# Page loop of a mixture-of-experts layer: registers loaded eight at a time, and a matmul that reads its weights where they lie

## The chip, the cores and the metric

One core of a Trainium2 chip runs the whole kernel. The metric is the device time of one execution in microseconds. Engines are named as in the profile: PE is TensorE (PEld its weight load), DVE VectorE, ACT ScalarE, POOL GpSimd, SP SyncE; a "q" behind a name is that engine's sequencer.

## The reference

A token mixer, a differential attention and a mixture of experts, over 4 x 513 tokens of 256 features. The change lies in the experts alone. With `xf` the normalised tokens (2052 x 256), `relu2(v)` = max(v, 0) squared, and `combine` the weights of the 8 experts of 64 that the router picks for each token:

```
def body(acc, ew):
    wu, wd, c = ew                      # 256x128, 128x256, 2052
    return (acc + c[:, None] * (relu2(xf @ wu) @ wd), None)
routed, _ = jax.lax.scan(body, jnp.zeros_like(xf), (up_w, down_w, combine.T))
shared = relu2(xf @ shared_up_w) @ shared_down_w
return (routed + shared).reshape(B, S, Hd)
```

## The kernel before

The first part (lines up to 1063) does mixer and attention for the four batches. The second part (from line 1077) does the experts. It keeps all expert weights in SBUF, in `wres`: 64 blocks of `WC` = 512 columns, of which the first `DC * I` = 256 hold the up matrix and the last 256 the down matrix. Half of them (`early_in`) are loaded ahead, the other half (`late_in`) once the page loop starts.

The router sorts token rows into **pages** of 128 rows that all go to one expert; there are `PAGES` = 192. GpSimd scatters the rows to `x_pages` in DRAM (L1310). VectorE works out which expert owns each page, and writes the 192 numbers to `table` (L1633), one row of integers.

Then the **page loop** runs, 24 bodies of `UB` = 8 pages, each engine with its own program, tied by semaphores. For page i:

- SP loads its 128 rows into buffer i mod 8 (`load_rows`, L1231), once the scatter of page i-8 has landed (`y_out`), since that scatter reads its row numbers from this buffer.
- PE transposes it (`turn_rows`, L1785), DVE takes the transposed page out of PSUM (`take_x`, L1639), PE multiplies by the up matrix (`up`, L1792).
- ACT takes the relu out of PSUM (`rectify`, L1387), DVE squares it (`square`, L1644), PE multiplies by the down matrix (`down`, L1798), ACT copies the result to `y` (`take_y`, L1391), which has 4 buffers.
- POOL scatters the 128 rows of `y` to `y_rows` in DRAM (L1317).

The weights of a page reach PE through `wst`, 4 buffers of 512 columns: ACT reads the page's expert from `table` into a register and copies the block of `wres` (`stage`, L1380 to L1383), three pages ahead.

The order on an engine is the order of the code. In a body, ACT does for each page `take_y(i-1)`, `stage(i+3)`, `rectify(i+1)`; PE does `turn_rows(i+2)`, `up(i+1)`, `down(i)`; DVE does `take_x(i+2)`, one `combine`, `square(i+1)`. Body 0 and the last are written out, those between are a loop on the engine.

From body 12 on, SP reads back one tile of sums a body (`load_sums`, L1248, 1 MB), after the eight page loads, and DVE adds it up (`combine`, L1653), one step a page; in body k the loads wait for the scatters of body k-1. After the loop the last five tiles are read and added, and ACT stores the output.

Of the kernel before, what the change touches and what calls it, by code (L numbers as in the profile page):

```python
# [6 lines left out]
ALU = mybir.AluOpType  # L7
# [4 lines left out]
I32 = mybir.dt.int32  # L12
# [15 lines left out]
def vit_layer(nc, x, cls_tok, W0, W1, Wo, Wq1, Wq2, Wk1, Wk2, Wv, Wc, lq1, lk1, lq2, lk2,  # L28
              router_w, correction_bias, up_w, down_w, shared_up_w, shared_down_w, out):
    B, S, D, E = x.shape  # L30
    P = 128
    T = S + 1
    DC = D // P
# [15 lines left out]
    NX = up_w.shape[0]  # L49
    I = up_w.shape[2]  # L50
# [16 lines left out]
    PAGES = (TOPK * N + (P - 1) * NX + NX - TOPK) // P  # L67
# [15 lines left out]
    with ExitStack() as ctx:  # L83
        def sb(name, shape, dt=F32):
            return ctx.enter_context(nc.sbuf_tensor(name, shape, dt))
# [4 lines left out]
        ps = ctx.enter_context(nc.psum_tensor("ps", [P, 8, 512], F32))  # L90
# [986 lines left out]
    UB = 8  # L1077
    NB = NTI // UB
    WB = 4
    HALF = NB // 2  # L1080
    IDW = D
    WC = DC * I + D
# [3 lines left out]
    with ExitStack() as ctx:  # L1086
# [6 lines left out]
        ps = ctx.enter_context(nc.psum_tensor("ps2", [P, 8, 512], F32))  # L1093

        wres = sb("wres", [P, NX * WC])
# [44 lines left out]
        ended = sb("ended", [PAGES // 2, NG2 * NX])  # L1140
        e_col = sb("e_col", [PAGES // 2, 2])
        e_all = sb("e_all", [1, PAGES], I32)
        table = sb("table", [1, PAGES], I32)
        hsh = sb("hsh", [P, NS, XT * P])
        hid = sb("hid", [P, 2, P])
        yb = work[:, 0:TOPK * D]
# [4 lines left out]
        used = UB * XW + 2 * D  # L1151
        y = over_x2t[:, used:used + WB * D].rearrange("p (u n) -> p u n", u=WB)
        r = over_x2t[:, used + WB * D:used + WB * D + 2 * P].rearrange("p (u n) -> p u n", u=2)
        wst = hsh
        XB = 3
        IN_LOOP = NTI // 2 // UB
        LATE = NX - 32
# [10 lines left out]
        w_of = wres[:, :].rearrange("p (e n) -> p e n", n=WC)  # L1168
# [153 lines left out]
        def _(act):  # L1322
# [48 lines left out]
            for g in range(B + 1):  # L1371
                a, z = groups[g]
# [4 lines left out]
                for t in range(a + 1, z):  # L1377
                    copies(t)

            def stage(i, u):  # L1380
                e = act.value_load(table[0:1, bass.ds(i, 1)], min_val=0, max_val=NX - 1)
                nc.scalar.copy(wst[:, u, :], w_of[:, bass.ds(e, 1), :].rearrange("p a n -> p (a n)")  # L1382
                               ).then_inc(wst_sb, 1)  # L1383

            def rectify(i, u):
                act.wait_ge(up_ps, i + 1)
                nc.scalar.activation(r[:, u % 2, :], ps[:, 2 + u % 2, 0:P], ACT.Relu).then_inc(relu_sb, 1)  # L1387

            def take_y(i, u):
                act.wait_ge(down_ps, i + 1)  # L1390
                nc.scalar.copy(y[:, u % WB, :], ps[:, 4 + u % 2, 0:D]).then_inc(y_sb, 1)  # L1391

            def body(k, first, last):
                for u in range(UB):
                    i = k * UB + u
                    if not first or u >= 1:
                        if not first or u >= WB + 1:
                            act.wait_ge(y_out[(u - 1 - WB) % UB], k * 16 + (16 if u >= WB + 1 else 0))
                        take_y(i - 1, (u - 1) % UB)
                    if not last or u + 3 < UB:  # L1400
                        stage(i + 3, (u + 3) % WB)
                    if not first or u >= 1:
                        act.wait_ge(hid_sb, i)
                    if not last or u + 1 < UB:
                        rectify(i + 1, u + 1)

            act.wait_ge(table_sb, 1)
            act.wait_ge(sdown_ps, NT)
            act.wait_ge(early_in, 16 * 2 * (LATE // 8))
            for i in range(3):  # L1410
                stage(i, i)
            rectify(0, 0)
            body(0, True, False)
            with act.Fori(1, LATE // UB - 1) as k:
                body(k, False, False)
# [14 lines left out]
        def _(dve):  # L1430
            nc.vector.memset(mv[:, :, :], 1.0).then_inc(clear_sb, 1)
            nc.vector.memset(have[:, 0, :], 0.0).then_inc(clear_sb, 1)
            nc.vector.memset(score[:, :, XT, :], 1.0).then_inc(clear_sb, 1)
            nc.vector.memset(lastp[:, :], 0.0)
            nc.vector.memset(one_row[:, :], 1.0)

            def stats(g):
# [35 lines left out]
            def link(ins):  # L1473

                step[0] += 1
                ins.then_inc(route, 1)
                dve.wait_ge(route, step[0])
# [137 lines left out]
            for g in range(NG2):  # L1615
# [7 lines left out]
                if g == NG2 - 1:  # L1623
                    for k in range(2):
                        last = nc.vector.tensor_scalar(ended[:, :], ends[0:PAGES // 2, :, :].rearrange("p g e -> p (g e)"),
                                                       page_no[:, k:k + 1], 0.0, ALU.is_le, ALU.add,
                                                       accum_out=e_col[:, k:k + 1])
# [2 lines left out]
                    last.then_inc(ecol_sb, 1)  # L1630
            dve.wait_ge(table_ps, 1)
            link(nc.vector.tensor_copy(e_all[:, :], ps[0:1, BT, 0:PAGES]))
            nc.vector.tensor_scalar(table[:, :], e_all[:, :], NX - 1, None, ALU.bitwise_and).then_inc(table_sb, 1)  # L1633
            for g in (NG2 - 1, NG2):
                add_shared(g)

# [47 lines left out]
        def _(pe):  # L1684
            pe.wait_ge(pool_c2, 7)
            pe.wait_ge(w_in, 2 * 16)
            for c in range(DC):
                last = nc.tensor.transpose(ps[:, 7, c * NX:(c + 1) * NX], rw_raw[0:NX, c * P:(c + 1) * P],
                                           ident[0:NX, 0:NX])
# [83 lines left out]
            for k in range(2):  # L1773
                last = nc.tensor.matmul(ps[0:1, BT, PAGES // 2 * k:PAGES // 2 * (k + 1)], e_col[:, k:k + 1],
                                        ident[0:PAGES // 2, 0:PAGES // 2], start=True, stop=True)
# [6 lines left out]
            def turn_rows(i, u, uses):  # L1782
                pe.wait_ge(xg_in[u], uses)
                for c in range(DC):
                    last = nc.tensor.transpose(ps[:, u % 2, P * c:P * (c + 1)], xg[:, u, c:D:DC], ident[:, :])  # L1785
                last.then_inc(xt_ps, 1)

            def up(i, u):
                pe.wait_ge(xgt_sb, i + 1)
                pe.wait_ge(wst_sb, i + 1)  # L1790
                for c in range(DC):
                    last = nc.tensor.matmul(ps[:, 2 + u % 2, 0:P], wst[:, u % WB, I * c:I * (c + 1)],  # L1792
                                            xgt[:, u % 2, c, :], start=(c == 0), stop=(c == DC - 1))
                last.then_inc(up_ps, 1)

            def down(i, u):
                pe.wait_ge(hid_sb, i + 1)
                nc.tensor.matmul(ps[:, 4 + u % 2, 0:D], hid[:, u % 2, :], wst[:, u % WB, DC * I:WC], start=True,  # L1798
                                 stop=True).then_inc(down_ps, 1)

            def body(k, first, last):
                for u in range(UB):
                    i = k * UB + u
                    pe.wait_ge(xgt_sb, i + 1)
                    if not last or u + 2 < UB:
                        turn_rows(i + 2, (u + 2) % UB, k * 16 + 16 * ((u + 2) // UB + 1))
                    if not last or u + 1 < UB:
                        if not first or u >= 1:
                            pe.wait_ge(relu_sb, i)
                        up(i + 1, (u + 1) % UB)  # L1810
                    if not first or u >= 2:
                        pe.wait_ge(y_sb, i - 1)
                    down(i, u)

            turn_rows(0, 0, 16)
            turn_rows(1, 1, 16)
            up(0, 0)
            body(0, True, False)
            with pe.Fori(1, NB - 1) as k:
                body(k, False, False)  # L1820
            body(NB - 1, False, True)


# [27 lines left out]
```

## Time and profile before

| | us |
|---|---|
| median of 3 runs | 1535.39 |
| lowest, highest | 1531.48, 1538.13 |
| the profiled execution's own time | 1542.45 |
| its span | 1540.5 |
| PE busy | 1209.7 (79%) |
| DVE busy | 921.9 (60%) |
| ACT busy | 760.2 (49%) |
| POOL busy | 422.8 (27%) |

Durations below come from the one profiled execution. Shares of busy time are means over stages with different limits: POOL is busy for 27% of the span, and in the page loop for more than half of it. In the rows, a time ahead of a line is its start in us from the start of the span, and a bracket holds the engine's idle time just before it and what ended that.

### The profile page before, as it was taken

How to read it: one execution, taken by the hardware profiler on the slowest of the kernel's cores; microseconds unless marked ns; L12 is line 12 of the kernel's file. 1: busy time of each engine (PE TensorE's matmuls, PEld its weight loads, DVE VectorE, ACT ScalarE, POOL GpSimd, SP SyncE). 2: the span in 40 equal slices, each digit the busy share in tenths (PEclk: the TensorE clock that was granted, in tenths of full speed). 3: DMA queues.
4: the chain of work that ended last, by engine and by line, in shares of the span. 5: the costliest groups of instructions: out<-in, count | busy, mean ns of one | idle time of the engine just before them, and what ended most of it. 6: DMA issues, size and time to landing. Idle time of an engine off the chain costs nothing. (4 is left out here: it accounts for less than half of the span.)

```text
span 1540.5 us, 23811 instructions
## 1 busy us (share of the span) xinstructions
PE 1209.7 (79%) x6408; PEld 923.9 (60%) x6408; DVE 921.9 (60%) x2560; ACT 760.2 (49%) x2127; POOL 422.8 (27%) x436
## 2 busy tenths in 40 slices
PE   6889989899999899988898994754153499978771
PEld 5556776666776677776666773533132387766661
DVE  4347775665767566767559772888801144456667
ACT  2156554465545474546456651243131377766671
POOL 0000110101111101111102111177775276655551
PEclk9889978898969898969899766587676799999996
DMA  9893000002000000000000003822224755666555
GB/s 219 272 351 128 22 8 1 1 1 69 11 5 1 2 15 1 15 1 1 1 14 1 1 1 104 267 98 109 106 109 137 235 166 177 181 219 188 188 164 195
DMA packets 121336, 145.78 MB, mean 95 GB/s; under 512 B 28922, under 2 KB 108417, under 8 KB 119182
## 3 DMA queue, kind: packets, MB, share of 16 engines
q1 hardware_dynamic: 103306, 107.74, 23.1%
q0 software_dynamic: 15616, 34.72, 6.2%
q10 hardware_dynamic: 2312, 2.10, 0.4%
q8 instruction: 45, 0.74, 0.2%
q14 instruction: 57, 0.47, 0.1%
HBM read 76.78 MB, written 76.07 MB: 99 GB/s over the span
## 5 line engine op out<-in xcount | busy, mean ns | idle before, releaser
L521 ACT ACTIVATE pr<-ps,negm 128x128 f32<-128x128 f32 (+3 forms) x512 | 265.7, 525 | 197.2 <-DVE negm L765 195.8
L765 DVE TENSOR_REDUCE negm<-ps 128x2 f32<-128x256 f32 (+3 forms) x256 | 209.5, 820 | 103.9 <-PE ps L998 103.6
L1317 POOL DMA_INDIRECT y_rows<-x2t x192 | 190.2, 991 | 142.1 <-ACT x2t L1391 74.1
L390 POOL TENSOR_TENSOR ysq<-y 128x512 f32<-128x512 f32 (+1 forms) x20 | 20.8, 1038 | 757.6 <-DVE y L715 757.6
L1023 PEld LDWEIGHTS ps<-v,att_t 128*128 128x128 f32 x1280 | 198.5, 220 | 47.1 <-issue 34.6
L1023 PE MATMUL ps<-v,att_t 128*128 128x32 f32 x1280 | 198.2, 290 | 19.2 <-DVE yraw L697 15.3
L996 PE MATMUL ps<-k,q 128*128 128x128 f32 (+3 forms) x512 | 194.8, 440 | 12.8 <-ACT q L474 4.9
L1310 POOL DMA_INDIRECT x_pages<-wres,slot x136 | 131.5, 967 | 66.2 <-issue 36.5
L1382 ACT COPY hsh<-wres 128x512 f32 x192 | 118.8, 619 | 62.6 <-issue 60.0
L1008 PE MATMUL ps<-ident,pr 128*128 128x128 f32 x640 | 133.5, 311 | 17.1 <-DVE pr L776 17.1
L1798 PE MATMUL ps<-hsh,hid 128*128 128x256 f32 x384 | 129.9, 421 | 16.4 <-DVE hid L1644 12.6
L776 DVE SCALAR_TENSOR_TENSOR pr<-pr,coef 128x128 f32<-128x128 f32 (+3 forms) x256 | 139.3, 545 | 2.3
L1785 PE MATMUL ps<-ident,x2t 128*128 128x128 f32 x384 | 81.9, 297 | 69.7 <-DMA x2t<-x_pages 69.5
L996 PEld LDWEIGHTS ps<-k,q 128*128 128x128 f32 x512 | 112.1, 221 | 38.2 <-issue 20.2
L1639 DVE COPY x2t<-ps 128x256 f32<-128x256 f32 x192 | 80.8, 421 | 81.9 <-PE ps L1785 78.6
L1785 PEld LDWEIGHTS ps<-ident,x2t 128*128 128x128 f32 x384 | 72.3, 199 | 94.5 <-issue 55.0
L998 PE MATMUL ps<-causal,identb 128*128 128x128 bf16 x512 | 123.8, 247 | 0.0
L1792 PE MATMUL ps<-x2t,hsh 128*128 128x128 f32 x768 | 123.0, 285 | 0.1
L1644 DVE TENSOR_TENSOR hid<-x2t 128x128 f32<-128x128 f32 x192 | 56.2, 293 | 106.5 <-ACT x2t L1387 98.5
L1008 PEld LDWEIGHTS ps<-ident,pr 128*128 128x128 f32 x640 | 96.5, 185 | 21.6 <-DVE pr L776 21.1
L1792 PEld LDWEIGHTS ps<-x2t,hsh 128*128 128x128 f32 x768 | 107.8, 203 | 0.6 <-DVE x2t L1639 0.5
L521 ACT ACTIVATION_READ_ACCUMULATOR pr<-ps,negm 128x1 f32 x512 | 101.5, 198 | 0.0
(267 smaller groups left out, 2069.6 us busy)
## 6 DMA issues: line engine op xcount, KB each, us to landing
x_pages<-empty_row SPq DMA_DIRECT2D x8, 3264.0 KB, 25.4
x2t<-x_pages SPq DMA_DIRECT2D x192, 128.5 KB
xraw<-in_x_dram SPq DMA_DIRECT2D x4, 2048.0 KB, 9.2
wres<-in_L_ffn_up_w_dram SPq DMA_DIRECT2D x8, 1024.0 KB, 11.9
wres<-in_L_ffn_down_w_dram SPq DMA_DIRECT2D x8, 1024.0 KB, 12.2
wsh<-y_rows SPq DMA_DIRECT2D x6, 1024.0 KB, 5.3
work<-y_rows SPq DMA_DIRECT2D x6, 1024.0 KB
wres<-y_rows SPq DMA_DIRECT2D x4, 1024.0 KB, 9.0
```

The source lines that it names most:

```text
L521: e = nc.scalar.activation(pr[:, n % 2, m, po[i]:po[i] + nk], score_view(i)[:, m, :], ACT.Exp, bias=negm[:, n % 2, i, m:m + 1], accum_out= ...
L765: nc.vector.tensor_reduce(negm[:, n % 2, i, :], score_view(i), AX_X, ALU.max, negate=True).then_inc(max_sb, 1)
L776: nc.vector.scalar_tensor_tensor(out=pr[:, n % 2, 0, cut], in0=pr[:, n % 2, 1, cut], scalar=coef[:, n % 2, i:i + 1], in1=pr[:, n % 2, 0, cut],
L996: nc.tensor.matmul(dst[:, m, :], q4[:, n % 2, m, P * i:P * (i + 1)], k4[:, n % 2, 0:nk], start=True, stop=False)
L998: last = nc.tensor.matmul(dst[:, m, P * i:nk], identb[:, :], causal[:, :], start=False, stop=True)
L1008: last = nc.tensor.transpose(ps[:, TP + c % 2, P * j:P * (j + 1)], pr[:, n % 2, 0, po[i] + P * j:po[i] + P * (j + 1)], ident[:, :])
L1023: last = nc.tensor.matmul(ps[:, YB, VD * i:VD * (i + 1)], att_t[:, po[i] + P * j:po[i] + P * (j + 1)], v[:, j, VD * n:VD * (n + 1)], start ...
L1310: nc.gpsimd.indirect_dma_start(xs[:, :], bass.IndirectOffsetOnAxis(slot[0:m, t, j:j + 1].bitcast(U32), 0), xc[0:m, k, j, :], None).then_in ...
L1317: nc.gpsimd.indirect_dma_start(ys[:, :], bass.IndirectOffsetOnAxis(xg[:, u, IDW:IDW + 1].bitcast(U32), 0), y[:, i % WB, :], None, bounds_c ...
L1785: last = nc.tensor.transpose(ps[:, u % 2, P * c:P * (c + 1)], xg[:, u, c:D:DC], ident[:, :])
L1792: last = nc.tensor.matmul(ps[:, 2 + u % 2, 0:P], wst[:, u % WB, I * c:I * (c + 1)], xgt[:, u % 2, c, :], start=(c == 0), stop=(c == DC - 1))
L1798: nc.tensor.matmul(ps[:, 4 + u % 2, 0:D], hid[:, u % 2, :], wst[:, u % WB, DC * I:WC], start=True, stop=True).then_inc(down_ps, 1)
```

## The change

- `table` gets one entry ahead and some behind, is set to zero first, and holds the expert's number times `WC`, the column offset in `wres`, in place of the number.
- ACT loads the offsets of the pages that a body will stage, eight in one instruction, at the head of the body; the three pages ahead of body 0 have a load of their own. The runtime check of the value's bounds goes.
- `stage` copies 256 columns, the up matrix alone. `wst` stays at 4 buffers.
- PE loads eight offsets too, at the head of its body, and `down` reads the down matrix from `wres` at a register's offset.
- PE now waits for the expert weights itself: for the early ones ahead of the loop, for the late ones ahead of body 4, for which its loop is cut in two.

```diff
-        table = sb("table", [1, PAGES], I32)
+        table = sb("table", [1, PAGES + UB], I32)
...
-        wst = hsh
+        wst = hsh[:, :, 0:DC * I]
...
-            def stage(i, u):
-                e = act.value_load(table[0:1, bass.ds(i, 1)], min_val=0, max_val=NX - 1)
-                nc.scalar.copy(wst[:, u, :], w_of[:, bass.ds(e, 1), :].rearrange("p a n -> p (a n)")
-                               ).then_inc(wst_sb, 1)
+            def offsets(i, n):
+                _, at = nc.values_load_multi_w_load_instructions(
+                    table[0:1, bass.ds(i + 1, n)], engines=(mybir.EngineType.Activation,), min_val=0,
+                    max_val=(NX - 1) * WC, skip_runtime_bounds_check_because="the table holds a number below 64 times WC")
+                return at
+
+            def stage(at, u):
+                nc.scalar.copy(wst[:, u, :], wres[:, bass.ds(at, DC * I)]).then_inc(wst_sb, 1)
...
             def body(k, first, last):
+                at = offsets(k * UB + 3, UB - 3 if last else UB)
                 for u in range(UB):
...
                     if not last or u + 3 < UB:
-                        stage(i + 3, (u + 3) % WB)
+                        stage(at[u], (u + 3) % WB)
...
+            at = offsets(0, 3)
             for i in range(3):
-                stage(i, i)
+                stage(at[i], i)
...
+            nc.vector.memset(table[:, :], 0)
...
-            nc.vector.tensor_scalar(table[:, :], e_all[:, :], NX - 1, None, ALU.bitwise_and).then_inc(table_sb, 1)
+            link(nc.vector.tensor_scalar(e_all[:, :], e_all[:, :], NX - 1, None, ALU.bitwise_and))
+            nc.vector.tensor_scalar(table[:, 1:PAGES + 1], e_all[:, :], WC, None, ALU.mult).then_inc(table_sb, 1)
...
-            def down(i, u):
+            def down(i, u, at):
                 pe.wait_ge(hid_sb, i + 1)
-                nc.tensor.matmul(ps[:, 4 + u % 2, 0:D], hid[:, u % 2, :], wst[:, u % WB, DC * I:WC], start=True,
-                                 stop=True).then_inc(down_ps, 1)
+                nc.tensor.matmul(ps[:, 4 + u % 2, 0:D], hid[:, u % 2, :], wres[:, bass.ds(at + DC * I, D)],
+                                 start=True, stop=True).then_inc(down_ps, 1)
 
             def body(k, first, last):
+                at = offsets(k * UB, UB)
                 for u in range(UB):
...
+            pe.wait_ge(early_in, 16 * 2 * (LATE // 8))
             turn_rows(0, 0, 16)
...
-            with pe.Fori(1, NB - 1) as k:
+            with pe.Fori(1, LATE // UB) as k:
+                body(k, False, False)
+            pe.wait_ge(late_in, 16 * 2 * ((NX - LATE) // 8))
+            with pe.Fori(LATE // UB, NB - 1) as k:
                 body(k, False, False)
```

How it moves instructions. Here is ACT at the head of the loop's body before (the y copy, the stage, the relu, the next y copy); ISA is a register operation of the sequencer, TENSOR_LOAD the register load:

```order
L1391 COPY x2t<-ps 128x256 [waits down_ps]
L1381 ISA
L1381 TENSOR_LOAD table
L1381 ISA x2
L1382 ISA
L1382 COPY hsh<-wres 128x512
L1386 REGISTER_ALU [waits hid_sb2]
L1387 ACTIVATE x2t<-ps 128x128 [waits up_ps]
```

and the same place now (the y copy is L1395, the stage L1387, the relu L1391):

```order
L1423 ISA
L1381 TENSOR_LOAD table
L1403 REGISTER_ALU
L1395 COPY x2t<-ps 128x256 [waits down_ps,y_out3]
L1387 ISA
L1387 COPY hsh<-wres 128x256
L1390 REGISTER_ALU [waits hid_sb2]
L1391 ACTIVATE x2t<-ps 128x128 [waits up_ps]
```

The load has gone from behind every y copy to ahead of the body's first one, where it is followed by that copy's waits.

PE at the head of its body before (the transposes, the up matmul, the down matmul):

```order
L1783 ISA [waits xgt_sb]
L1785 MATMUL ps<-ident,x2t 128x128 [waits xg_in2]
L1785 MATMUL ps<-ident,x2t 128x128
L1789 REGISTER_ALU [waits relu_sb]
L1792 MATMUL ps<-x2t,hsh 128x128 [waits wst_sb,xgt_sb]
L1792 MATMUL ps<-x2t,hsh 128x128
L1812 REGISTER_ALU
L1798 MATMUL ps<-hsh,hid 128x256 [waits hid_sb2,y_sb2]
```

and now:

```order
L1805 TENSOR_LOAD table
L1791 ISA [waits xgt_sb]
L1793 MATMUL ps<-ident,x2t 128x128 [waits xg_in2]
L1793 MATMUL ps<-ident,x2t 128x128
L1797 REGISTER_ALU [waits relu_sb]
L1800 MATMUL ps<-x2t,hsh 128x128 [waits wst_sb,xgt_sb]
L1800 MATMUL ps<-x2t,hsh 128x128
L1827 REGISTER_ALU
L1812 ISA [waits hid_sb2,y_sb2]
L1812 MATMUL ps<-wres,hid 128x256
```

A load stands ahead of the body's first transposes, and ahead of each down matmul a register operation, which has taken over the matmul's waits for `hid` and `y`.

## Rows read from the trace of the kernel before

**Rows 1.** The page's first line, and PE's transposes (L1785): first and last start.

```profile
span 1540.5 us, 23811 instructions
...
L1785 PE MATMUL ps<-ident,x2t x384: 272/280/489, 1182.8 to 1504.4; 128*128 128x128 f32 x192
```

**Rows 2.** Groups from 1100 to 1540 us: busy us, mean ns | idle before, releasers.

```profile
L1382 ACT COPY hsh<-wres 128x512 f32 x192 | 118.8, 619 | 62.6 <-issue 60.0
L1391 ACT COPY x2t<-ps 128x256 f32<-128x256 f32 x192 | 70.8, 369 | 28.6 <-DMA y_rows<-x2t 16.2 <-PE ps L1798 9.9
L1387 ACT ACTIVATE x2t<-ps 128x128 f32<-128x128 f32 x192 | 52.3, 272 | 49.3 <-PE ps L1792 48.5
```

**Rows 3.** Timeline of ACT from 1236 to 1240 us: one page of the first half.

```profile
1238.26 0.37 ACT L1391 COPY x2t<-ps 128x256 f32<-128x256 f32 x1
1238.98 0.62 ACT L1382 COPY hsh<-wres 128x512 f32 x1 [0.34 <-issue]
1239.50 0.27 ACT L1387 ACTIVATE x2t<-ps 128x128 f32<-128x128 f32 x1
1239.67 0.37 ACT L1391 COPY x2t<-ps 128x256 f32<-128x256 f32 x1
```

**Rows 4.** Timelines of POOL from 1230 to 1242 us and from 1335 to 1341 us.

```profile
1239.40 0.98 POOL L1317 DMA_INDIRECT y_rows<-x2t  x1 [0.43 <-issue]
...
1338.20 0.98 POOL L1317 DMA_INDIRECT y_rows<-x2t  x1 [0.30 <-issue]
1339.49 0.98 POOL L1317 DMA_INDIRECT y_rows<-x2t  x1 [0.30 <-issue]
```

**Rows 5.** Timeline of PE from 1444.5 to 1447.5 us: transposes of two pages.

```profile
1445.05 0.39 PE L1785 MATMUL ps<-ident,x2t 128*128 128x128 f32 x2
...
1446.20 0.39 PE L1785 MATMUL ps<-ident,x2t 128*128 128x128 f32 x2
```

**Rows 6.** Time to landing of the scatters (L1317, 1250 to 1340 us), of the sums (L1248).

```profile
DMA to landing us min/median/max: 2.2/2.5/3.0
...
DMA to landing us min/median/max: 4.9/5.4/12.0
```

**Rows 7.** Pieces of the chain that ended last: start, us, what.

```profile
1224.87 2.05 DMA x2t<-x_pages
...
1468.16 2.17 DMA x2t<-x_pages
...
1470.47 0.48 PE ps L1785 x2
...
1475.82 5.11 DMA y_rows<-x2t
```

**Rows 8.** Timeline of SP's queue: four of the twelve sums.

```profile
1348.37 0.44 SPq L1248 DMA_DIRECT2D wsh<-y_rows  x1
...
1463.01 0.43 SPq L1248 DMA_DIRECT2D wsh<-y_rows  x1
...
1475.74 0.43 SPq L1248 DMA_DIRECT2D work<-y_rows  x1
...
1501.60 0.44 SPq L1248 DMA_DIRECT2D work<-y_rows  x1
```

**Rows 9.** Instructions on `table`, and ACT's register operations at L1382 and L1417: ns min/median/max, first and last start.

```profile
L1381 ACTq TENSOR_LOAD <-table x192: 272/283/741, 1158.3 to 1503.5; - x192
L1633 DVE TENSOR_SCALAR table<-e_all x1: 247/247/247, 1119.4 to 1119.4; 1x192 int32<-1x192 int32 x1
...
L1382 ACTq FUSED_REGOPS  x192: 46/46/51, 1159.3 to 1504.0; - x192
...
L1417 ACTq MOVE  x1: 38/38/38, 1242.0 to 1242.0; - x1
```

**Rows 10.** Timeline of ACT from 1471 to 1473 us: relu and y copy at a body's head.

```profile
1471.49 0.28 ACT L1387 ACTIVATE x2t<-ps 128x128 f32<-128x128 f32 x1 [0.27 <-PE ps L1792]
1471.86 0.37 ACT L1391 COPY x2t<-ps 128x256 f32<-128x256 f32 x1
```

More of the change, by code:

```diff
@@ L1794, in up, with offsets @@
                 last.then_inc(up_ps, 1)
-            def down(i, u):
+            def offsets(i, n):
+                _, at = nc.values_load_multi_w_load_instructions(
+                    table[0:1, bass.ds(i + 1, n)], engines=(mybir.EngineType.PE,), min_val=0,
+                    max_val=(NX - 1) * WC, skip_runtime_bounds_check_because="the table holds a number below 64 times WC")
+                return at
+            def down(i, u, at):
                 pe.wait_ge(hid_sb, i + 1)
-                nc.tensor.matmul(ps[:, 4 + u % 2, 0:D], hid[:, u % 2, :], wst[:, u % WB, DC * I:WC], start=True,
-                                 stop=True).then_inc(down_ps, 1)
+                nc.tensor.matmul(ps[:, 4 + u % 2, 0:D], hid[:, u % 2, :], wres[:, bass.ds(at + DC * I, D)],
+                                 start=True, stop=True).then_inc(down_ps, 1)
             def body(k, first, last):
+                at = offsets(k * UB, UB)
                 for u in range(UB):
@@ L1812, in body @@
                         pe.wait_ge(y_sb, i - 1)
-                    down(i, u)
+                    down(i, u, at[u])
+            pe.wait_ge(early_in, 16 * 2 * (LATE // 8))
             turn_rows(0, 0, 16)
```

## The prediction

> **What bounds the kernel now.** I read the table of engines first, then the groups of instructions of the last 440 us, then the waits there, then the timelines of single pages, then the chain that ended last. The change touches only the page loop (192 pages in 24 bodies of 8; its transposes run from 1182.8 to 1504.4 us of a span of 1540.5 us [rows 1]); the attention part ahead of it is the same program. I call ScalarE's three operations of a page the stage (L1382, 512 columns), the relu (L1387) and the y copy (L1391).
>
> In pages 8 to 95 ScalarE sets the pace. Per page it has 0.619 + 0.369 + 0.272 = 1.26 us of work [rows 2]; in the timeline the three follow one another with overlaps of about 0.1 us, and the one hole, 0.34 us, stands ahead of the stage and is released by nothing but issue [rows 3]: the register load and its arithmetic on ScalarE's sequencer. y copy to y copy is 1.41 us. GpSimd looks as regular, but it follows: its scatter starts 0.77 us after the end of the y copy [rows 3, 4]. When it is behind, its scatters start 1.29 us apart [rows 4]; that is its floor. TensorE, when it waits for nothing, does a page in 1.15 us [rows 5]. So the order of limits is ScalarE 1.405, GpSimd 1.29, TensorE 1.15.
>
> In pages 96 to 191 the reading of sums (L1248, 1 MB) joins in once a body. It takes 5.4 us to land [rows 6], delays the scatters in flight (5.11 us, against 2.5 us in the first half [rows 6, 7]) and is followed by a page load of 2.17 us, one page of TensorE, a y copy, a scatter and its landing, on which SP waits before the next sum. Worked out: 5.15 (issue of the sum to the late landing) + 2.17 + 0.14 + 1.02 (first transpose to start of the relu) + 0.37 (relu to y copy) + 1.15 (copy and the wait to the scatter) + 2.6 + 0.14 = 12.7 us; the rows of SP show 12.73 us between two sums, and 13.93 us as the mean of 11 intervals [rows 7, 8]. ScalarE's pace is hardly in this chain.
>
> **The change part by part.** *The stage* moves 256 columns, not 512. A copy of 256 columns takes 0.369 us [rows 2], so 0.25 us a page goes from ScalarE. *The single load* goes: 0.283 us of load plus register arithmetic [rows 9], of which 0.34 us shows as the hole. ScalarE's page becomes about 1.405 - 0.25 - 0.34 = 0.8 us; it stops being the limit and GpSimd's 1.29 us is next.
>
> *The load of eight registers* is the unknown; call it s. It stands at the head of each body, on ScalarE between the relu of page 8k and the y copy of page 8k-1, on TensorE ahead of the transposes of page 8k+2. Behind it on ScalarE's queue is the y copy, and behind that the scatter, its landing, SP's next page load and the sum. The nearest row is the load of one register, 0.283 us [rows 9]. Below: 0.28, if width is free. Above: 8 x 0.283 = 2.3 us. I take 0.55: one load and seven more registers at the price of a register move, 0.038 us [rows 9], because the row is for one instruction and the added registers are no added instructions. The row in favour of the upper end is the same one: the load is seven times as long as a move, so most of it is the read, and nothing in this trace shows whether eight reads overlap. The Trainium skill (Runtime: NRT & Kernel Launch, Instruction fetch mechanics) says of the register loads from HBM at a launch that a TENSOR_LOAD costs about 200 ns per register, even in bulk; by it the eight would be an estimate of 1.6 us and the kernel about 14 us slower, not faster. The trace has no load of more than one register; its 0.283 us for one fits either.
>
> *First half, 11 bodies.* Now 8 x 1.405 = 11.25 us each. GpSimd's floor is 8 x 1.29 = 10.32. The round trip of a page buffer is the other floor. From the scatter of page 8k+1 to that of page 8k+7: landing 2.5 [rows 6], load 2.05 [rows 7], 0.15 to the transposes, 1.02 to the relu [rows 7, 10], 0.25 for the end of the loop (relu to y copy takes 0.37 now with the branch inside it, so this is at most 0.37), s, 1.14 for the y copy and the wait to the scatter; with two more scatters at 1.29 it is 9.7 + s. At s = 0.55 that is 10.25, just under GpSimd's floor. Gain 11 x 0.93 = **10.2 us**.
>
> *Second half, 12 bodies.* The y copy of page 8k-1 waits for the down matmul 0.37 us after the relu starts; behind the load it starts after 0.25 + 0.05 + s. That exposes s - 0.07 = 0.48 us a body, 12 x 0.48 = 5.8 us lost. The new register operation ahead of each down matmul carries its waits (0.046 us, as the one ahead of the stage [rows 9]), once a body on the chain: 0.6 us lost. Against it, about ten of the bodies take over 12.73 us and have several pages at ScalarE's or TensorE's pace in them; I give them 0.5 us each, 5 us. Net **1.4 us lost** (bounds: 8 gained, if all come down to the floor plus the load; 22 lost at s = 2.3).
>
> *Edits at nothing.* DVE's memset and one more operation on the table: the table is written at 1119.4 us [rows 9], and the first page's rows are transposed at 1182.8 us [rows 1]; 63 us of cover, and without it 0.25 us. TensorE's waits for the early experts and, ahead of body 4, for the late ones: ScalarE had passed the same waits by its first load at 1158.3 us and its second loop's start at 1242.0 us [rows 9], both ahead of TensorE's place for them. TensorE's load itself: it has 8 x (1.29 - 1.15) = 1.1 us a body to spare, and it falls beside ScalarE's. Reading the second weight matrix in place is the same 256 columns for TensorE. Should TensorE's load go uncovered, it is s - 1.1 us a body.
>
> **Sum.** -10.2 + 1.4 = -8.8 us. The profiled execution took 1542.45 us, so it would take 1533.6; the median of the three runs shown is 1535.39, 7 us under the profiled one, and by the same difference I forecast **1526.6 us**. If nothing else moves, its own range is 1519 to 1534.
>
> **Rivals.** *A. Each register costs what the read costs.* s = 8 x (0.283 - 0.046) = 1.9. For it: the length of the single load against other register operations [rows 9]. Against: nothing but that it is one instruction. Place: the head of ScalarE's body. First half: 9.7 + 1.9 = 11.6 against 11.25, 3.8 us lost; second half 12 x 1.83 + 0.6 - 5 = 17.6 lost. Together 21.4 slower, **1556.8 us**. It decides from s = 0.97 (no gain left) and is over 0.5% slower from s = 1.3. The skill's rule named above is this rival with 0.2 us a register: an estimate of 1550 us.
>
> *B. A load of about 1 us.* The gain of the first half, 11 x 0.56 = 6.2, is given back in the second, 12 x 0.93 + 0.6 - 5 = 6.8: **1536 us**. For it: the sum is small against the chain of transfers, and every path from one body to the next has the load in it.
>
> *C. The second half gains too.* Its intervals are 12.73 us at the least and 13.93 in the mean [rows 8], and a faster ScalarE and TensorE may bring all to 12.7 + 0.48 = 13.2 against 13.93: 8 us gained in place of 1.4 lost, **1517 us**. Against: sums of 5.4 us, landings and page loads make up the chain there, and none of them changes.
>
> *D. The change does less than it says:* the order of the instructions shows one load a body on each engine and the stage at 256 columns, so only its price is open; no chance of its own.
>
> **How the numbers follow.** My forecast has 0.42: of it 0.33 over 0.5% faster and 0.09 within (0.5% is 7.7 us, about what a measurement of this kernel can tell from no change). A has 0.35, slower. B 0.15: 0.13 within, 0.02 faster. C 0.08, faster. So faster 0.43, same 0.22, slower 0.35. The range goes from C's 1517 to A's 1557; a load near the upper bound and a gain beyond C's are left out, less than 2 in 10.
>
> **What would show it.** The duration of the eight-register TENSOR_LOAD on ScalarE and TensorE: 0.5 us as forecast, near 1.0 for B, 1.6 to 2.3 for A. Scatter to scatter in pages 8 to 95: 1.29 to 1.31 us as forecast; 1.45 and a hole ahead of the y copy at the head of each body for A. The stage at 0.37 us and no hole ahead of it in every case. SP's sums 13 to 14 us apart as forecast, over 15 for A, 13.2 throughout for C. I am wrong in the mechanism if ScalarE still sets the pace between heads of bodies, or if TensorE does with over 1.29 us a page.

## The result, and the profile after

| | before | after |
|---|---|---|
| median of 4 runs each, us | 1536.76 (1531.48 to 1540.85) | 1575.33 (1574.86 to 1579.46) |
| profiled execution, us | 1542.45 | 1575.72 |
| its span, us | 1540.5 | 1574.0 |
| scatter of page 8 to scatter of page 96, us | 124.6 | 149.4 |
| scatter of page 96 to the last scatter, us | 164.0 | 172.6 |

The ratio is 1.0264, 95% interval 1.0224 to 1.0304: slower. Ratios here and below are of runs in the faster of the chip's two states, and are not the quotients of the medians beside them. The span grew by 33.5 us, and the two stretches of the page loop hold it: 24.8 us in pages 8 to 96, which were to gain 10.2, and 8.6 us behind them, which were to lose 1.4. (Both are read from the starts of L1317 in POOL's timeline. The scatter of page 8 starts at 1222.1 us before and at 1222.5 after, and 29.5 to 29.8 us follow the last scatter in both.)

The page's first line, and the loads from `table` (ns min/median/max, first and last start), which answer to [rows 1, 9]:

```profile
span 1574.0 us, 23327 instructions
...
L1381 ACTq TENSOR_LOAD <-table x25: 540/551/955, 1158.9 to 1529.8; - x25
L1805 PEldq TENSOR_LOAD <-table x24: 1933/2108/2313, 1184.4 to 1529.8; - x24
```

ScalarE's load of eight takes 0.551 us (median), just what the prediction took. TensorE's load of the same eight words takes 2.108 us. The groups from 1100 to 1574 us, beside [rows 2]:

```profile
L1317 POOL DMA_INDIRECT y_rows<-x2t x192 | 191.9, 999 | 174.0 <-ACT x2t L1395 135.7 <-issue 38.2
L1793 PE MATMUL ps<-ident,x2t 128*128 128x128 f32 x384 | 88.1, 316 | 114.8 <-DMA x2t<-x_pages 70.5 <-issue 44.3
L1387 ACT COPY hsh<-wres 128x256 f32 x192 | 78.2, 408 | 5.2 <-issue 5.2
```

The stage is shorter (0.408 us, not the 0.369 forecast from a copy out of PSUM) and the hole ahead of it is gone, from 62.6 us in all to 5.2. ScalarE has ceased to be the limit, as forecast. But ahead of TensorE's transposes stand 44.3 us of idle time that end in nothing but issue. It falls at 24 places, one a body, with 0.84 to 2.30 us at each. Here is one, in the timeline of PE from 1296 to 1305 us:

```profile
1297.17 0.48 PE L1793 MATMUL ps<-ident,x2t 128*128 128x128 f32 x2 [0.57 <-DMA x2t<-x_pages]
1297.48 0.61 PE L1800 MATMUL ps<-x2t,hsh 128*128 128x128 f32 x4
1297.93 0.60 PE L1812 MATMUL ps<-wres,hid 128*128 x2
1300.64 0.70 PE L1793 MATMUL ps<-ident,x2t 128*128 128x128 f32 x2 [2.11 <-issue]
1301.13 1.06 PE L1800 MATMUL ps<-x2t,hsh 128*128 128x128 f32 x4
1301.98 1.06 PE L1812 MATMUL ps<-wres,hid 128*128 x2
```

The array runs dry for 2.11 us, and then the same matmuls take 0.70, 1.06 and 1.06 us in place of 0.48, 0.61 and 0.60. The windows show the clock beside it (PEclk, the first figure behind POOL's, is the granted clock):

```profile
core 0: us, PE busy (x) PEld busy (x) DVE busy (x) ACT busy (x) POOL busy (x), PEclk, DMA share, GB/s
1298.60:1300.60 2.00, 0.00 (x0) 0.00 (x0) 0.23 (x1) 0.68 (x2) 0.91 (x2) 0.96 0.74 230
1300.60:1303.80 3.20, 3.16 (x13) 2.88 (x14) 1.01 (x3) 0.95 (x3) 0.97 (x1) 0.50 0.46 141
1303.80:1311.00 7.20, 6.81 (x46) 6.18 (x46) 4.00 (x12) 5.28 (x18) 5.00 (x5) 1.00 0.41 122
```

Behind the idle 2 us the granted clock is 0.50, the 1.2 GHz level, for 3.2 us. The chain that ended last passes through both (start, us, what):

```profile
1291.98 2.68 DMA y_rows<-x2t
...
1294.86 2.17 DMA x2t<-x_pages
...
1297.17 0.48 PE ps L1793 x2
1297.65 0.45 PE ps L1800 x4
1298.09 0.43 PE ps L1812 x2
1298.53 2.11 issue
1300.64 0.70 PE ps L1793 x2
1301.33 0.85 PE ps L1800 x4
1302.19 0.87 PE ps L1812 x2
...
1303.08 0.38 ACT x2t L1395
...
1304.22 0.89 POOL y_rows L1317
...
1305.82 2.58 DMA y_rows<-x2t
```

This is the round trip of a page buffer: landing of a scatter, load of the next page, matmuls, y copy, scatter, landing. The load adds 2.11 us to it once a body, and the page behind it takes 0.70 + 0.85 + 0.87 = 2.42 us in place of 1.36. Together 3.17 us a body. The bodies of the first half take 149.4 / 11 = 13.6 us, where 10.3 were forecast: 3.3 us more. That this is so near 3.17 is chance: the runs below put 2.4 us of it on the load of eight, and the rest is there without that load (runs 1 and 4).

### The profile page after: what moved, and what is told of

Its sections match the earlier page's. It is cut to its first block and busy times, and to the rows that moved or that the text cites. A ratio compares the mean times of both kernels' runs of the same rounds, so it can differ in the third digit from the quotient of the medians.

```text
span 1574.0 us, 23327 instructions
## 1 busy us (share of the span) xinstructions
PE 1212.6 (77%) x6408; PEld 935.8 (59%) x6409; DVE 929.9 (59%) x2562; ACT 722.6 (46%) x2127; POOL 424.9 (27%) x436
## 5 line engine op out<-in xcount | busy, mean ns | idle before, releaser
L1317 POOL DMA_INDIRECT y_rows<-x2t x192 | 191.9, 999 | 174.0 <-ACT x2t L1395 135.7
L1023 PEld LDWEIGHTS ps<-v,att_t 128*128 128x128 f32 x1280 | 201.7, 223 | 44.6 <-issue 33.2
L1793 PE MATMUL ps<-ident,x2t 128*128 128x128 f32 x384 | 88.1, 316 | 114.8 <-DMA x2t<-x_pages 70.5
L1812 PE MATMUL ps<-wres,hid 128*128 x384 | 132.9, 431 | 0.7 <-DVE hid L1652 0.7
L1800 PE MATMUL ps<-x2t,hsh 128*128 128x128 f32 x768 | 133.1, 302 | 0.1
L998 PE MATMUL ps<-causal,identb 128*128 128x128 bf16 x512 | 124.6, 248 | 0.0
L1800 PEld LDWEIGHTS ps<-x2t,hsh 128*128 128x128 f32 x768 | 118.2, 220 | 0.6 <-DVE x2t L1647 0.5
L1395 ACT COPY x2t<-ps 128x256 f32<-128x256 f32 x192 | 71.4, 372 | 82.8 <-PE ps L1812 64.4
L1391 ACT ACTIVATE x2t<-ps 128x128 f32<-128x128 f32 x192 | 53.3, 277 | 121.9 <-PE ps L1800 121.3
```

Of the source, the lines that this page charges most:

```text
L998: last = nc.tensor.matmul(dst[:, m, P * i:nk], identb[:, :], causal[:, :], start=False, stop=True)
L1023: last = nc.tensor.matmul(ps[:, YB, VD * i:VD * (i + 1)], att_t[:, po[i] + P * j:po[i] + P * (j + 1)], v[:, j, VD * n:VD * (n + 1)], start ...
L1317: nc.gpsimd.indirect_dma_start(ys[:, :], bass.IndirectOffsetOnAxis(xg[:, u, IDW:IDW + 1].bitcast(U32), 0), y[:, i % WB, :], None, bounds_c ...
L1812: nc.tensor.matmul(ps[:, 4 + u % 2, 0:D], hid[:, u % 2, :], wres[:, bass.ds(at + DC * I, D)], start=True, stop=True).then_inc(down_ps, 1)
```

## The experiments

Theory T: TensorE's load costs the time, by its length of 2.1 us at one go and by the clock behind it. Rival R: ScalarE's load at the head of its body, ahead of the y copy, costs it. Beside runs 1 to 4 the kernel before took 1535.53 us (28 runs, 1526.0 to 1550.65); ratios are to the kernel before on the same chip. "First half" and "second half" are the two stretches of the table above, each from one profiled execution.

**1. ScalarE's part alone.** TensorE's part goes back to what it was, and with it the stage of 512 columns.

```diff
-        wst = hsh[:, :, 0:DC * I]
+        wst = hsh
...
-                nc.scalar.copy(wst[:, u, :], wres[:, bass.ds(at, DC * I)]).then_inc(wst_sb, 1)
+                nc.scalar.copy(wst[:, u, :], wres[:, bass.ds(at, WC)]).then_inc(wst_sb, 1)
...
-                nc.tensor.matmul(ps[:, 4 + u % 2, 0:D], hid[:, u % 2, :], wres[:, bass.ds(at + DC * I, D)],
+                nc.tensor.matmul(ps[:, 4 + u % 2, 0:D], hid[:, u % 2, :], wst[:, u % WB, DC * I:WC],
...
-                at = offsets(k * UB, UB)
...
-                    down(i, u, at[u])
+                    down(i, u, None)
```

> The change on ScalarE alone: eight registers per load at the head of ScalarE's body, but the stage copies 512 columns again and TensorE loads no register, its down matmul reads the staged copy. Theory 1 (all of the loss comes from TensorE's load, ScalarE's part does what was forecast): 1526 to 1533 us, scatters 1.29 to 1.31 us apart in pages 8 to 95, ScalarE's load 0.55 us. Rival (ScalarE's load at the head of the body costs as much as it saves, in the half with the sums above all): 1536 us or more, SP's sums over 14.4 us apart.

Measured: 1546.02 us, ratio 1.0060 (1.0022 to 1.0097). The first half takes 124.1 us, half a microsecond less than before; the second 171.8, which is 7.8 more, with the sums 14.7 us apart. So theory 1 missed, and both marks of its rival came: ScalarE's part does not give the gain that was forecast for it. Of the change's 2.6% at most 0.6% is here.

The first half shows where its gain went. Means over its eleven bodies: most scatters start 1.29 to 1.32 us apart, GpSimd's floor, but two intervals of each body take 1.53 and 1.96 us. From the scatter of page 8k+1 to that of page 8k+7 it is 8.71 us, where the working of the prediction has 7.66 (9.7 + s, less two scatters at 1.29). In the body whose first and last of these starts are shown, it is 8.20:

```profile
1281.65 0.99 POOL L1317 DMA_INDIRECT y_rows<-x2t  x1 [0.30 <-issue]
...
1289.85 0.98 POOL L1317 DMA_INDIRECT y_rows<-x2t  x1 [0.74 <-ACT x2t L1395]
```

**2. The same, with ScalarE's load behind the body's first y copy.**

```diff
-                at = offsets(k * UB + 3, UB - 3 if last else UB)
...
                         take_y(i - 1, (u - 1) % UB)
+                    if u == 0:
+                        at = offsets(k * UB + 3, UB - 3 if last else UB)
```

> As the run with ScalarE's part alone, but the load stands behind the body's first y copy, not ahead of it. If the head of the body exposes s - 0.07 = 0.48 us in each of the 12 bodies with sums, this is 4 to 6 us faster than the load at the head; if that exposure isn't there, the two are within 2 us.

Measured: 1537.18 us, ratio 0.9996 (0.9960 to 1.0033). The first half takes 118.1 us, 6.5 less than before: ScalarE's part gives the first half a gain once nothing waits behind the load. How much is uncertain: the same code took 121.3 us there in run 8 and 121.0 in run 10, so 3 to 6 us. The second half takes 168.7, 4.7 more. Run 2 is 8.8 us faster than run 1 by the medians, but the intervals of the two ratios just overlap, and run 7 finds nothing for the same move. In the second half, for which the prediction had put the exposure of the load at 0.48 us a body, the two differ by 3.1 us, 0.26 a body. So R, if it is real, is small: it can't be the 2.6%.

**3. TensorE loads four at a time, twice a body.** All else is the changed kernel.

```diff
-                at = offsets(k * UB, UB)
                 for u in range(UB):
                     i = k * UB + u
+                    if u % 4 == 0:
+                        at = offsets(k * UB + u, 4)
...
-                    down(i, u, at[u])
+                    down(i, u, at[u % 4])
```

> The changed kernel with TensorE's load cut into two of four registers, ahead of pages 0 and 4 of a body. Theory 1 (TensorE pays about 0.26 us for each register): each load 1.0 to 1.1 us, the same sum of load time as before, in two smaller pieces that hide better: 1550 to 1570 us. Rival (TensorE pays about 2 us for a load of whatever width): each load 2.0 to 2.1 us, 24 x 2 us and more on top: over 1600 us.

Measured: 1545.65 us, ratio 1.0067 (1.0019 to 1.0115). Its load, its timeline of PE behind one load, and the window of that stretch:

```profile
L1805 PEldq TENSOR_LOAD <-table x48: 997/1018/1382, 1183.4 to 1511.9; - x48
```

```profile
1290.00 0.50 PE L1793 MATMUL ps<-ident,x2t 128*128 128x128 f32 x2 [1.11 <-issue]
1290.34 0.62 PE L1800 MATMUL ps<-x2t,hsh 128*128 128x128 f32 x4
1290.79 0.60 PE L1812 MATMUL ps<-wres,hid 128*128 x2
```

```profile
1240.00:1300.00 60.00, 50.40 (x325) 43.35 (x324) 28.90 (x81) 37.65 (x123) 40.28 (x41) 1.00 0.54 164
```

The load takes what theory 1 said, and the time is 4 us below its range. Two loads of 1.018 us make 2.04 us a body, as much as one of 2.108, and three quarters of the loss is gone. The array still runs dry for 1.11 us here and for 0.65 us at the other load of this body (1295.58 us), but the granted clock is 1.00 from 1240 to 1300 us; in the changed kernel it is 0.89 in the same window. So the length of one stop counts more than the sum. The stops are not free: the first half takes 131.5 us, 9.0 more than in run 4, and the second 168.4, 3.0 less.

**4. TensorE loads one at a time, behind the up matmul of each page.**

```diff
-                at = offsets(k * UB, UB)
...
+                    at = offsets(i, 1)
...
-                    down(i, u, at[u])
+                    down(i, u, at[0])
```

> The changed kernel with TensorE loading one register a page, behind the up matmul of the next page and ahead of the wait for the squared page. Theory 1 (0.26 us a register): each load 0.3 to 0.5 us, it runs while the array works on the transposes and the up matmul queued ahead of it, and the loop comes down to GpSimd's 1.29 us a page: 1522 to 1535 us, faster than before. Rival (2 us a load of any width): a page takes over 3 us, 1800 us or more.

Measured: 1545.52 us, ratio 1.0053 (1.0014 to 1.0092), in the interval of run 1. The load takes what theory 1 said, but the kernel is not faster than before, and bodies of the first half take 11.1 us, not 10.3.

```profile
L1805 PEldq TENSOR_LOAD <-table x192: 295/303/703, 1186.4 to 1510.8; - x192
```

This is the cleanest test of T, since it differs from the changed kernel in the width and place of TensorE's loads and in nothing else. The sum of load time is no smaller, 2.4 us a body against 2.1, and the first half falls from 149.4 to 122.5 us, 2.4 us a body; the second from 172.6 to 171.4. Beside run 1 the loads cost nothing that shows, but here the stage is shorter too, and runs 7 and 11 find a cost. At a load the weight loads of TensorE wait 0.16 to 0.42 us or not at all, in their timeline from 1290 to 1300 us, of which this is one:

```profile
1291.61 0.30 PEld L1812 LDWEIGHTS ps<-wres,hid 128*128 128x128 f32 x2 [0.16 <-issue]
```

There the rest of the 0.303 us lies beside matmuls already queued.

**5. TensorE's part alone**: its load of eight, the down matmul in place, the stage of 256 columns. ScalarE loads one offset a page.

```diff
-                at = offsets(k * UB + 3, UB - 3 if last else UB)
...
-                        stage(at[u], (u + 3) % WB)
+                        stage(offsets(i + 3, 1)[0], (u + 3) % WB)
```

> TensorE's part of the change alone: the down matmul in place with eight registers a load on TensorE, and the stage at 256 columns, but ScalarE loads one register a page behind each y copy, as before. If TensorE's load of 2.1 us is the whole loss, this stands where the changed kernel does, 1565 to 1585 us, and bodies of pages 8 to 95 take 13.3 to 13.8 us. If ScalarE's load at the head adds its own, this is 5 us or more faster than the changed kernel.

Measured: 1566.44 us, ratio 1.0243 (1.0184 to 1.0303); the kernel before took 1533.3 us beside runs 5 to 8 (14 runs). That is nearly all of the 1.0264. First half 146.5 us (13.3 a body, as theory T had it), second 171.8. With runs 1, 4 and 5 T stands: each part was taken alone, and TensorE's carries the loss, by its load of eight at the head of the body.

**6. Matmuls queued ahead of TensorE's load**, to tell the idle time from the clock behind it.

```diff
+            def fill(n):
+                for _ in range(n):
+                    nc.tensor.matmul(ps[:, 6, 0:D], ident[:, :], wres[:, 0:D], start=True, stop=True)
...
+                if not first:
+                    fill(4)
                 at = offsets(k * UB, UB)
```

> The changed kernel with four extra matmuls of 256 columns (into a PSUM bank that nobody reads; they compute nothing that is used) queued on TensorE just ahead of each load of eight registers, 1.8 us of work at the full clock that can run while the load blocks the sequencer. Theory (besides the 2.1 us, each load costs about 1 us because TensorE stood idle and the next matmuls run at half clock): the clock stays at 1.0 behind the load, bodies of the first half go from 13.6 to about 12.6 us, 1550 to 1562 us. Rival (the lower clock costs nothing, the load alone does): no faster than the changed kernel, 1570 to 1590 us.

Measured: 1567.29 us, ratio 1.0211 (1.0154 to 1.0267), not apart from the changed kernel, and in neither of the two ranges. PE from 1296 to 1301 us (here the fill is L1812 and the down matmul L1816), and a window behind the load:

```profile
1297.06 1.89 PE L1812 MATMUL ps<-wres,ident 128*128 128x256 f32 x8
1299.34 0.50 PE L1793 MATMUL ps<-ident,x2t 128*128 128x128 f32 x2 [0.39 <-issue]
```

```profile
1299.30:1302.40 3.10, 3.06 (x23) 2.98 (x23) 1.70 (x5) 1.67 (x6) 1.28 (x2) 1.00 0.49 145
```

The array is busy under the load, the clock stays at 1.00 behind it, and the first half falls from 149.4 to 140.3 us, 0.83 us a body; the slow page had cost 1.06. (Each half is from one execution; the code of run 2 took 118.1 and 121.3 us there in two.) The transposes still come 2.3 us late, and that is what stays. The second half takes 183.3 us, 10.7 more, which ate the gain; why the same fill costs so much there was not looked into further.

**7. Both loads covered**: run 4 with ScalarE's load moved as in run 2.

```diff
-                at = offsets(k * UB + 3, UB - 3 if last else UB)
...
+                    if u == 0:
+                        at = offsets(k * UB + 3, UB - 3 if last else UB)
```

> Both loads where something hides them: TensorE loads one register a page behind the up matmul, ScalarE eight behind the body's first y copy. Theory: like the run with single loads on TensorE, less the exposure of ScalarE's load at the head: 1532 to 1540 us, bodies of the first half 10.4 to 10.7 us. If ScalarE's placement is worth nothing here, it equals the run with single loads, 1.005 of before.

Measured: 1541.33 us, ratio 1.0061 (1.0038 to 1.0084). First half 122.1 us (11.1 a body), second 170.6. It stands where run 4 does (1.0053), so the move of ScalarE's load is worth nothing here. TensorE's part is no gain even with its loads behind queued work: run 2, which leaves TensorE alone, is faster by 0.65%.

**8. Where run 2 loses its gain again.** Windows of the kernel before, then of run 2:

```profile
1340.00:1400.00 60.00, 47.04 (x270) 38.68 (x271) 31.07 (x90) 37.83 (x101) 34.17 (x35) 0.94 0.67 210
...
1450.00:1500.00 50.00, 38.55 (x241) 32.70 (x241) 32.26 (x91) 34.65 (x91) 29.57 (x31) 1.00 0.57 175
```

```profile
1340.00:1400.00 60.00, 46.87 (x253) 40.14 (x252) 32.46 (x91) 34.70 (x95) 31.06 (x32) 0.83 0.62 199
...
1450.00:1500.00 50.00, 42.42 (x250) 37.19 (x249) 32.98 (x93) 33.43 (x92) 29.49 (x30) 0.89 0.51 157
```

The granted clock is 0.83 and 0.89 in these windows in place of 0.94 and 1.00; over the whole second half it is 0.87 in place of 0.95. The chain of run 2 shows a place: a page load of 4.76 us behind a sum, and then a page at the lower level, where [rows 7] have 0.48 us for the transposes.

```profile
1470.00 4.76 DMA x2t<-x_pages
...
1474.81 0.70 PE ps L1794 x2
1475.51 0.85 PE ps L1801 x4
1476.36 0.87 PE ps L1813 x2
```

So four matmuls of fill were queued ahead of the transposes that wait for this load, in the bodies with sums only, on top of run 2:

```diff
+                    if sums and u == UB - 2:
+                        fill(4)
```

> ScalarE's part with the load behind the first y copy, and in the bodies with sums four extra matmuls of 256 columns (result unused) on TensorE ahead of the transposes of page 8k+8, where it stands idle for 2.1 us and then runs one and a half pages at half clock. Theory (the second half is longer than before because a faster pace lets TensorE idle longer and its clock falls): clock 1.0 behind the wait, sums 12.7 to 13.1 us apart at the end, 1520 to 1530 us. Rival (the transfers set it whatever the clock): 1537 us, as without the extra matmuls, or more.

Measured: 1533.41 us (10 runs, 1518.48 to 1542.69), ratio 0.9984 (0.9951 to 1.0017). The window answers to the last of each above:

```profile
1450.00:1500.00 50.00, 43.77 (x271) 37.55 (x270) 33.03 (x95) 32.54 (x91) 30.77 (x32) 1.00 0.53 157
```

The clock is back at 1.00 (0.99 over the whole second half), and the second half takes 158.8 us in the profiled execution, 9.9 less than in run 2, with the sums 13.4 us apart in place of 14.3. But that execution reached the scatter of page 96 7.0 us later than run 2's, 3.9 us of it ahead of page 8 and the rest up to page 96, where the two kernels run the same code; the median misses the theory's range, and the intervals of the ratios overlap. That the idle time ahead of these pages lowers the clock is shown: in the second half TensorE waits for over 2 us at one go for a page load 3 times in the kernel before, 10 times in run 2 and never in run 8 (1.84 us at most), and its granted clock is 0.95, 0.87 and 0.99. That it is worth time to fill it is not settled.

**9 to 11. The sums taken apart.** If the reading of sums sets the second half, the way to keep a gain is to change it. Each sum of 1 MB is read in four pieces of 256 KB, behind every second page load of the next body, with a semaphore for each piece. Run 9 is this on the kernel before, run 10 on run 2, run 11 on run 4.

```diff
-            def load_body(k):
+            def load_body(k, t=None):
                 for u in range(UB):
                     sp.wait_ge(y_out[u], k * 16)
                     load_rows(k * UB + u, u)
+                    if t is not None and t >= 0 and u % 2:
+                        load_part(t, u // 2)
...
+            def load_part(t, q):
+                if t >= 2:
+                    sp.wait_ge(yacc_sb, TOPK * (t - 2) + 2 * q + 2)
+                sp.dma_start(yin(t)[0:P, 2 * D * q:2 * D * (q + 1)],
...
-                load_body(k)
-                t = k - HALF
-                if t >= 2:
-                    sp.wait_ge(yacc_sb, TOPK * (t - 1))
-                load_sums(t)
+                load_body(k, k - HALF - 1)
+            for q in range(4):
+                load_part(IN_LOOP - 1, q)
```

> The kernel before, with each 1 MB reading of sums cut into four of 256 KB, issued behind every second page load of the next body in place of in one piece between two bodies; DVE waits for each piece by itself. Theory (in the second half the chain of sum, page load, one page and scatter sets the body, not ScalarE's pace): bodies of the second half fall from 13.9 us towards ScalarE's 11.3 us, 1505 to 1520 us. Rival (the bytes moved set the second half): no faster than 1530 us.

> The same spreading of the sums, with ScalarE's eight-register load behind the first y copy (TensorE as before). If the gain of ScalarE's part is given back only because the sums set the second half, it now shows in both halves: bodies of 10.5 to 11 us throughout, 8 to 18 us less than the spreading alone, 1495 to 1508 us. If it is lost elsewhere, the two are equal.

> The same spreading, with the whole change but TensorE's load cut into one register a page behind the up matmul. If a single load of 0.30 us hides behind the work queued on the array, within 3 us of the version with ScalarE's part alone; if it stands in the path of the down matmul, 4 us or more slower than that.

Measured, with the kernel before at 1533.96 us beside them (13 runs):

| run | median us | ratio | first half | second half |
|---|---|---|---|---|
| 9, on the kernel before | 1512.99 | 0.9891 (0.9822 to 0.9960) | 124.1 | 145.7 |
| 10, on run 2 | 1507.97 | 0.9839 (0.9768 to 0.9910) | 121.0 | 145.4 |
| 11, on run 4 | 1518.70 | 0.9907 (0.9870 to 0.9945) | 125.2 | 146.2 |

A piece lands in 3.3 us at the median where a sum took 5.4 [rows 6]. The times to landing: of run 9's pieces, of the scatters between 1350 and 1470 us in the kernel before, and of the same in run 9.

```profile
DMA to landing us min/median/max: 2.8/3.3/5.0
```

```profile
DMA to landing us min/median/max: 2.1/3.2/6.2
```

```profile
DMA to landing us min/median/max: 2.2/3.1/3.9
```

The median scatter is no quicker; the late ones are gone, like the one of 5.11 us in the chain before [rows 7]. Run 9's window from 1400 us:

```profile
1400.00:1450.00 50.00, 44.39 (x267) 35.80 (x268) 35.46 (x100) 37.89 (x102) 32.88 (x34) 1.00 0.67 199
```

The second half takes 18.3 us less and the clock is 1.00, with no fill. How much of that is the late landings, how much the clock and how much the order of the reads was not taken apart. Run 9 is in its theory's range, with about 12.3 us a body. All three beat both kernels.

Run 10 is the fastest, though its interval overlaps that of run 9. What its theory said did not come: the gain was to show in both halves, and the second halves of runs 9 and 10 are equal (145.7 and 145.4). So the sums alone were not what took ScalarE's gain there; what sets the pace of 12.3 us is open. That ScalarE's part adds to the pieces is likely from the first half and not shown by the time.

Run 11 is 10.7 us slower than run 10, which is the second branch of its expectation: the single loads stand in the path of the down matmul. The weight loads of the down matmul over the page loop, in run 11 and then in run 10:

```profile
L1823 PEld LDWEIGHTS ps<-wres,hid 128*128 128x128 f32 x364 | 54.3, 188 | 24.6 <-issue 20.9
```

```profile
L1824 PEld LDWEIGHTS ps<-hsh,hid 128*128 128x128 f32 x364 | 55.0, 191 | 5.5 <-ACT x2t L1403 2.7 <-issue 1.5
```

They wait 20.9 us for nothing but issue in place of 1.5, at the same granted clock of 1.00. Register load and register operation are both in this, and no run parts them.

## Why the prediction was wrong

Its 1526.6 us and its range of 1517 to 1557 both missed 1575.33; so did its chances, which had faster ahead.

- **The step that failed is in *Edits at nothing*:** "TensorE's load itself: it has 8 x (1.29 - 1.15) = 1.1 us a body to spare, and it falls beside ScalarE's." One s stood for both engines. ScalarE's s = 0.55 came out (0.551 us), with luck: it was a guess from the price of a move, and in run 2 the same load has a median of 0.661 us. TensorE's is 2.108. The only row of a register load was ScalarE's [rows 9], and it was carried over to an engine on which the trace of before has none. Run 5, with TensorE's part alone, holds nearly the whole loss, and run 4, with nothing changed but the width and place of TensorE's load, loses 0.5% in place of 2.6%.
- **The form of that term was wrong too.** By "s - 1.1 us a body" 2.108 would have cost 1.0 us a body over 10.3, some 11 us in the first half against the forecast: near no change. Measured were 2.4 us a body over run 4. The spare time is a mean over eight pages, but the load stops the array at one point of the round trip of a page buffer, where its whole length counts (run 3: the same sum in two stops loses a quarter as much in all), and the page behind it runs at 1.2 GHz, 1.06 us more (run 6: with the clock held, 0.83 us a body come back). That it is the place in the round trip which makes the whole length count is read from the chain; no run moved the load of eight elsewhere.
- **A second term failed, the first half's floor "9.7 + s".** The gain of 10.2 us was to come with ScalarE's load at the head. Run 1, which has that load and none on TensorE, gained 0.5: 11.28 us a body, not 10.32. From the scatter of page 8k+1 to that of page 8k+7 it took 8.71 us for 7.66. In the body shown with run 1 the excess is 0.54 us: 0.26 up to the transposes (1286.61 us), 0.16 more between relu and load, 0.17 between load and y copy (1288.70 us), which the working has at nothing, and 0.05 less elsewhere. What adds more in other bodies is open.
- **ScalarE's pace** went as forecast: no hole ahead of the stage, and in runs 1 and 2 most scatters are at GpSimd's floor. The body came nearest to it in run 2 (118.1 / 11 = 10.7 us), and the same code took 11.0 in runs 8 and 10. The stage itself was mis-sized, 0.408 us for 0.369, since a copy from PSUM stood in for one from SBUF; nothing hung on it.
- **The exposure of ScalarE's load** ahead of the y copy was forecast at 0.48 us a body in the second half. Between runs 1 and 2 it is 0.26 there, and between runs 4 and 7 the same move shows 0.8 us in the whole half and nothing in the ratios: too high, if it is there at all.
- **The second half** was forecast at 1.4 us lost. Run 1 lost 7.8 and run 2, without the exposure, 4.7 where the same working gives 5 gained. The credit of 0.5 us for ten bodies did not come, and the clock granted there fell (run 8's windows). That the clock fell is shown; its share of the time is not, and run 10 loses the gain at a clock of 1.00. In the changed kernel the sums stand 14.8 us apart in the mean, where 13 to 14 were forecast.
- **The rivals.** A had the right sign, and its 1.9 us for the load is near TensorE's 2.108, but on the wrong engine: it placed the price at the head of ScalarE's body. Its marks, 1.45 us from scatter to scatter and a hole ahead of the y copy, did not come as it had them. None of the rivals gave the two engines different prices or had the clock in it.

The Trainium skill (Runtime: NRT & Kernel Launch, Instruction fetch mechanics) puts the register loads from HBM at a launch at about 200 ns a register even in bulk. The loads of these kernels are from SBUF. On TensorE they come near it, with (2.108 - 0.303) / 7 = 0.26 us for each further register; on ScalarE, with (0.551 - 0.283) / 7 = 0.038, they do not.

## What to carry to other kernels

Price an instruction on the engine that will issue it: a row of another engine's sequencer is a bound at best, and where none is there the range has to reach to the dearest reading of it. Batching saves where the price is for the instruction. Where it is for the element, as on TensorE here, it turned eight short stops that queued work mostly covered into one of 2.1 us that nothing covered, and the lower clock behind it was a second price. Spare time counted as a mean over a loop body did not cover a stop at one place in it. And test the half that looks right as well: ScalarE's part alone did not bring its forecast gain either.

## What the runs showed of the hardware

- The register load from SBUF scales with its count on TensorE, 0.303, 1.018 and 2.108 us for one, four and eight, and far less on ScalarE, 0.283 us for one and 0.551 to 0.661 for eight (medians of all runs). Why is open; no run looked for it.
- Behind an idle stretch of 2.11 us TensorE was granted 0.50, the 1.2 GHz level, for 3.2 us; in a stretch whose stops at the loads were 1.29 us at most (run 3, 1240 to 1340 us) it was granted 1.00 throughout.
- Four reads of 256 KB between page loads leave the median scatter beside them as it was (3.1 us, 3.2 before) and take the latest from 6.2 to 3.9 us (1350 to 1470 us); the second half with its twelve sums is 18.3 us shorter.
